# Quantising the feed-forward weights inside the attention turns, batch by batch, in a one-layer transformer kernel

## The chip, the core and the metric

The kernel runs on one core of one Trainium2 chip. TensorE (PE) multiplies, VectorE (DVE), ScalarE (ACT) and GpSimd (POOL) do the rest, and SyncE (SP) issues most of the DMAs. The metric is the device time of one launch in microseconds (us), lower is better.

## What is computed

2 sequences of 1024 tokens, width 512, go through a token lookup with a low-rank addition, causal attention with 16 heads of 32, and a gated feed-forward with 1408 hidden columns, whose weights and inputs are rounded to fp8 row by row. Cut down:

```python
h = tok_w[x] + 2.0 * (lora_A[x] @ lora_B)                  # 2048 rows of 512
q, k, v = split(layernorm(h) @ W_qkv.T)                    # 16 heads of 32
att = softmax(where(causal, q @ k.T / sqrt(32), -inf))
h = h + (att @ v) @ W_out.T
# feed-forward: xr and Wr are reordered by an index, then rounded to fp8 per row
qw = fp8(Wr / w_scale);  w_scale = max|Wr| per row / 448
g, u = qlinear(layernorm(h), w_gate)[:, down_idx], qlinear(layernorm(h), w_up)[:, down_idx]
t = silu(g) * u
h = h + qlinear(t, w_down)
```

## The kernel before

It has three blocks, one behind the other; between two blocks every engine waits for all others.

`prepare` (L128) walks over 26 weight tiles (4 of `w_down`, 128x1408, then 22 of gate and up, 128x512) and, in the same walk, over 16 token tiles of 128 rows. A weight tile takes its row maximum (L379), scale, ScalarE's scaling (L469), three steps on VectorE that make the rounding grid (L397, L400, L403), a subtraction on GpSimd (L341), a turn on TensorE (L519) and a copy (L479). A token tile is gathered by two indirect DMAs from GpSimd (L322), gets its low-rank part (L527, L531), mean and variance (L414, L419), 1/sigma on GpSimd (L332), and is turned (L538) and split into a high and a low part in `xT`, which holds both sequences. The gate and up weights go back to DRAM as bf16; `w_down` is scattered there by `down_idx`.

`attend` (L563) runs eight turns, one for each pair of a sequence and a group of four heads. Turn i scores, weights and adds up for pair i while it prepares pair i+1. The order is written out by hand and is the same on every engine: a turn has 12 steps of 4 slots (`STEPS`, `SLOTS`), and in it the pair of key projections comes first, then query projections in slots 0 and 1, values in 6 and 9, their turns back in 12 and 14, and 48 score tiles from slot 19 on, whose row maxima VectorE takes (L1070). Groups change every second turn (i // 2), so the weight pieces `w` (turn on TensorE L895, high part on ScalarE L994, low part on VectorE L1061) are done ahead of the first turn and in three turns, in slots 15 to 18. All of this goes through three banks `work` (`NB`): piece n waits until piece n-3 has left the bank. ScalarE takes the exponentials (L1021), GpSimd adds them up (L687) and normalises (L858). Each engine works its list in order, so a piece that waits holds all that stands behind it. In the first half turn (ahead of turn 0) only pair 0 is prepared.

`feed` (L1115) first turns `w_out` (L1459, L1292), then pipelines 16 tiles of 128 rows.

```python
    Q_SLOTS = [0, 1]
    V_SLOTS = [6, 9, 12, 14]
    FIRST_SCORES = 19
```

## Time and profile before

| what | us |
|---|---|
| median of 3 runs | 969.47 (968.24 to 970.54) |
| profiled execution, its own time | 967.15 |
| its span, first to last instruction | 965.4 |
| preparation, to the end of the block change | 161.0 |
| first half turn, pair 0 | 161.0 to 219.8 |
| turns 0 to 6 | 219.8 to 662.7 |
| turn 7 and the change of blocks | 662.7 to 715.1 |
| feed | 715.1 to 965.4 |

The stretches are read from where TensorE begins the key pair of each turn. PE is busy 80% of the span, DVE 67%, POOL 53%, ACT 43%. DMAs take little: 77 GB/s on the mean.

### The profile page before, as it was taken

Reading aid. Unit: us, or ns where it says so; the run is one execution under the profiler, and the core shown is the slowest. Engines: PE = TensorE matmul, PEld = TensorE weight load, DVE = VectorE, ACT = ScalarE, POOL = GpSimd, SP = SyncE. Lnnn points to the kernel's source line nnn. Section 1 sums busy time; section 2 is a strip of 40 time slices with the busy share of each in tenths; the row PEclk is TensorE's granted clock in tenths of the full one; section 3 lists DMA queues with packets and bytes.
Section 4 is the critical chain, followed back from the end, with each engine's and each line's share of the span. In section 5 each row is a group of like instructions: output and inputs, shape, how many; then the busy total and the mean of one; then the engine's idle time right before and its main releaser. Section 6 shows DMA issues by size and latency. Waiting matters only on the chain. (4 is left out here: it accounts for less than half of the span.)

```text
span 965.4 us, 12118 instructions
## 1 busy us (share of the span) xinstructions
PE 774.3 (80%) x4197; PEld 449.8 (47%) x4197; DVE 645.7 (67%) x1038; ACT 418.4 (43%) x613; POOL 511.2 (53%) x373
## 2 busy tenths in 40 slices
PE   2545545799989999999999998997948888998864
PEld 0222223566556466565564664654323444454431
DVE  3999995192572852845638538276625999999993
ACT  2333332102524524335354253453615677667753
POOL 3968865103575743947557468474101365565542
PEclk9999996858999999999999999998959899999996
DMA  6324552504205015032070230580032112110000
GB/s 199 87 89 138 158 181 77 131 1 112 54 13 142 1 46 142 12 93 51 14 175 1 64 93 12 142 296 24 7 102 77 34 66 66 55 44 23 22 22 34
DMA packets 43823, 74.74 MB, mean 77 GB/s; under 512 B 9453, under 2 KB 20871, under 8 KB 43639
## 3 DMA queue, kind: packets, MB, share of 16 engines
q1 hardware_dynamic: 38375, 59.85, 20.9%
q0 software_dynamic: 5392, 14.16, 5.8%
q8 instruction: 33, 0.54, 0.3%
q14 instruction: 23, 0.19, 0.1%
HBM read 31.63 MB, written 16.92 MB: 50 GB/s over the span
## 5 line engine op out<-in xcount | busy, mean ns | idle before, releaser
L687 POOL TENSOR_TENSOR attn_probs<-attn_probs 128x2048 f32<-128x2048 f32 (+3 forms) x70 | 227.4, 3248 | 104.2 <-PE attn_outT L931 70.5
L1070 DVE TENSOR_REDUCE attn_part_max<-attn_work 128x1 f32<-128x512 f32 (+3 forms) x384 | 191.9, 547 | 98.8 <-PE attn_work L914 76.3
L1021 ACT ACTIVATE attn_probs<-attn_scoresT 128x1024 f32<-128x1024 f32 (+1 forms) x192 | 151.2, 811 | 132.3 <-PE attn_scoresT L973 103.7
L911 PE MATMUL attn_work<-attn_k_stack,attn_q_stack 96*128 96x512 f32 (+3 forms) x384 | 145.4, 440 | 17.1 <-DVE attn_part_max L1070 8.3
L888 PE MATMUL attn_work<-xT,attn_w 128*128 128x512 f32 x576 | 148.2, 412 | 1.3 <-DVE attn_w L1061 1.3
L970 PE MATMUL attn_scoresT<-attn_q_stack,attn_k_stack 98*128 98x512 f32 (+3 forms) x384 | 125.1, 401 | 4.8 <-DMA attn_q_stack<-attn_max_rows 3.1
L888 PEld LDWEIGHTS attn_work<-xT,attn_w 128*128 128x128 f32 x576 | 111.1, 198 | 31.6 <-issue 8.9
L911 PEld LDWEIGHTS attn_work<-attn_k_stack,attn_q_stack 96*128 96x128 f32 x384 | 77.5, 210 | 78.5 <-issue 41.0
L1453 PE MATMUL feed_gu<-xT,feed_xT 128*128 128x352 bf16 x512 | 84.1, 319 | 25.2 <-DVE feed_gu_sb L1357 25.2
L931 PE MATMUL attn_outT<-attn_probs,attn_v 128*32 128x512 f32 (+3 forms) x768 | 85.5, 518 | 2.4 <-ACT attn_probs L1021 1.1
L970 PEld LDWEIGHTS attn_scoresT<-attn_q_stack,attn_k_stack 98*128 98x128 f32 x384 | 72.8, 200 | 27.1 <-ACT attn_probs L1021 11.1
L1453 PEld LDWEIGHTS feed_gu<-xT,feed_xT 128*128 128x128 bf16 x512 | 48.8, 99 | 58.6 <-DVE feed_gu_sb L1357 33.1
L1056 DVE TENSOR_TENSOR attn_qk<-attn_work,attn_qk 128x512 fp32r<-128x512 f32 x32 | 22.1, 692 | 79.0 <-ACT attn_qk L991 79.0
L531 PE MATMUL prep_lora<-prep_lb,prep_lrowT 16*128 16x512 f32 x32 | 33.1, 1135 | 46.4 <-ACT prep_lrowT L486 46.4
L991 ACT ACTIVATE attn_qk<-attn_work 128x512 fp32r<-128x512 f32 x32 | 19.1, 597 | 106.1 <-PE attn_work L888 106.1
L914 PE MATMUL attn_work<-attn_mask_keys,identb 128*128 128x128 bf16 x256 | 62.1, 245 | 0.0
L1442 PE MATMUL feed_proj<-feed_woT,feed_attn_in 128*128 128x512 f32 x128 | 60.4, 616 | 1.6 <-DVE feed_h L1372 0.9
L1098 DVE RECIPROCAL attn_rdenom<-attn_rdenom 128x128 f32<-128x128 f32 x64 | 57.1, 925 | 6.0 <-ACT attn_rdenom L1041 5.9
L849 POOL TENSOR_TENSOR attn_go<-onesf 128x1 f32<-128x1 f32 x8 | 1.5, 192 | 109.9 <-DVE attn_qk L1056 109.9
L973 PE MATMUL attn_scoresT<-attn_mask_queries,identb 128*128 128x128 bf16 x256 | 58.7, 235 | 0.0
L1357 DVE SCALAR_TENSOR_TENSOR feed_gu_sb<-feed_gu,feed_x_scale,xT 128x1408 f32<-128x1408 f32 x32 | 53.7, 1678 | 4.8 <-PE feed_gu L1453 4.8
L1482 PE MATMUL feed_down<-xT,feed_tT 128*128 128x512 bf16 x176 | 44.6, 406 | 5.4 <-ACT feed_tT L1299 5.4
(117 smaller groups left out, 1183.1 us busy)
## 6 DMA issues: line engine op xcount, KB each, us to landing
attn_q_stack<-attn_qk SPq DMA_DIRECT2D x96, 128.0 KB, 3.2
attn_k_stack<-attn_qk POOLq DMA_DIRECT2D x64, 128.0 KB, 4.7
h_scratch<-prep_hid SPq DMA_DIRECT2D x16, 256.0 KB, 2.0
attn_k_stack<-attn_qk SPq DMA_DIRECT2D x32, 128.0 KB, 3.9
attnT_scratch<-attn_attnT SPq DMA_DIRECT2D x16, 256.0 KB, 2.4
feed_attn_in<-attnT_scratch SPq DMA_DIRECT2D x16, 256.0 KB, 2.8
feed_h_in<-h_scratch SPq DMA_DIRECT2D x16, 256.0 KB, 3.1
out_dram<-feed_y SPq DMA_DIRECT2D x16, 256.0 KB, 2.0
```

What stands on the lines that cost most here:

```text
L687: eng.tensor_tensor(sums_at(s), sums_at(s), probs[:, PROBS_SLOT[s], :, 0:nq], ALU.add).then_inc(probs_added, 1)
L888: mm = pe.matmul(bank[:, :], w[:, y, wp, kc, :], xT[:, xp, kc, b * S + c * C:b * S + (c + 1) * C], start=(m == 0 and kc == 0), stop=(m == ...
L911: mm = pe.matmul(bank[:, 0:nk], q_stack[b][0:3 * HD, h, t * P:(t + 1) * P], k_stack[b][0:3 * HD, h, k0:k0 + nk], start=True, stop=not diag ...
L914: mm = pe.matmul(bank[:, nk - P:nk], identb[:, :], mask_keys[:, :], start=False, stop=True)
L931: mm = pe.matmul(outT[h * HD:(h + 1) * HD, q0 - c * C:q0 - c * C + nq], v[b][:, j, h * HD:(h + 1) * HD], probs[:, PROBS_SLOT[s], h, 0:nq], ...
L970: mm = pe.matmul(scoresT[hp][:, h2, 0:nq], k_stack[b][0:3 * HD + 2, h, j * P:(j + 1) * P], q_stack[b][0:3 * HD + 2, h, q0:q0 + nq], start= ...
L973: mm = pe.matmul(scoresT[hp][:, h2, 0:P], identb[:, :], mask_queries[:, :], start=False, stop=True)
L1021: act.activation(probs[:, PROBS_SLOT[s], hp * 2:hp * 2 + 2, 0:nq], scoresT[hp][:, :, 0:nq], ACT.Exp, scale=SM_SCALE).then_inc(probs_made, 1)
L1070: dve.tensor_reduce(part_max[:, k0 // C, h, t:t + 1], work[u][:, 0:nk], AX_X, ALU.max, negate=True).then_inc(work_free[u], 1)
L1098: dve.reciprocal(rdenom[:, cols], rdenom[:, cols]).then_inc(rdenom_made, 1)
L1442: mm = pe.matmul(proj[:, :], attn_in[:, u, k, :], woT[:, k, :], start=(k == 0), stop=(k == KC - 1))
L1453: mm = pe.matmul(gu[:, k, 0:GC], xT[:, m % 2, kc, :], wguT[:, kc, begin:begin + GC], start=(kc == 0), stop=(kc == KC - 1))
```

## The change

The block `prepare` is gone. Its token part moves to the head of `attend`, split by sequence: tiles 0 to 7, then the key and query projections of pair 0, then tiles 8 to 15. `xT` now holds one sequence; the turned rows of the second wait in `x_next` and are split ("xh") in turn 2. Turns go batch by batch: turns 0 to 3 are the four groups of sequence 0, 4 to 7 those of sequence 1, so the group changes every turn and `w` is loaded, turned and split for each of the eight.

The feed-forward weights become 19 units, done in turns 0 to 6, in slots 2 to 18. A gate/up unit is 128 rows of both matrices (1024 columns together), gathered by `down_idx` with two indirect DMAs from GpSimd, so that nothing is scattered later; a `w_down` tile is two units of 768 and 640 columns. Each unit has row maximum, scale and reciprocal on VectorE; scaling and the grid (absolute value times 2^20) on ScalarE; two fused steps on VectorE in place of three there and one on GpSimd; a turn on TensorE into a `work` bank; a copy to `unit_stage` on ScalarE; a store by SyncE. `w_out` is turned in turn 7 ("o"), where the feed weights and the first four tiles of feed's inputs are loaded too. `feed` therefore starts with its first projection.

In the diff, `late` is a buffer that holds `x_next` and the units' rows, grid and rounded values; the token buffers lie in `probs`, which turn 0 may use only when all tokens are done. The core of it:

```diff
+    UNITS, UNITS_OF, UNIT_COLS = [], [], 0
+    CUT = 6 * P
+    PARTS = [(0, CUT), (CUT, I_FF)]
+    pairs, downs = iter(range(NI)), iter(range(KC))
+    for plan in ("ggg", "ggg", "ggg", "dg", "dg", "d", "d"):
+        first = len(UNITS)
+        for kind in plan:
+            if kind == "g":
+                UNITS.append(("gu", next(pairs), 0))
+            else:
+                n = next(downs)
+                UNITS += [("down", n, 0), ("down", n, 1)]
+        UNITS_OF.append(range(first, len(UNITS)))
+    NU = len(UNITS)
+    assert NU == NI + 2 * KC
+    UNIT_AT = [{"load": -18, "max": 2, "bar": 4, "round": 7, "turn": 10},
+               {"load": -16, "max": 3, "bar": 9, "round": 12, "turn": 15},
+               {"load": 9, "max": 11, "bar": 14, "round": 16, "turn": 18}]
...
+    def token_steps(begin, end):
+
+        for m in range(begin, end + 3):
+            if m == begin:
+                yield from ((None, "la", m), (None, "la", m + 1), (None, "lm", m))
+            if m + 2 < end:
+                yield None, "la", m + 2
+            if m + 1 < end:
+                yield None, "lm", m + 1
+            if begin <= m - 2 < end:
+                yield None, "tt", m - 2
+            if m < end:
+                yield None, "th", m
+                if m + EMBS < NT:
+                    yield None, "tg", m + EMBS
+            if begin <= m - 1 < end:
+                yield None, "tn", m - 1
+            if begin <= m - 3 < end and m - 3 < QT:
+                yield None, "tl", m - 3
+
+    front = ORDER[0][-1]
+    front += [(0, "w", c) for c in range(KC)]
+    front += list(token_steps(0, QT))
...
+    def plan_half(i):
+
+        half, ahead = ORDER[i + 1], i + 1
+        if ahead < TURNS:
+            if i >= 0:
+                half[-1] += [(ahead, "k", c) for c in range(NC)]
+                for slot, c in zip(Q_SLOTS, range(NC)):
+                    half[slot].append((ahead, "q", c))
+            for slot, (kind, c) in zip(V_SLOTS, [(kind, c) for kind in ("v", "vt") for c in range(NC)]):
+                half[slot].append((ahead, kind, c))
+            if ahead + 1 < TURNS:
+                for c in range(KC):
+                    half[W_SLOT + c].append((ahead + 1, "w", c))
+            if ahead == G - 1:
+                for c in range(KC):
+                    half[W_SLOT + c].append((None, "xh", c))
+            for n in range(NSC):
+                half[FIRST_SCORES + n * (NS * SLOTS - 2 - FIRST_SCORES) // NSC].append((ahead, "s", n))
+            half[LAST_SLOT] += [(ahead, "m", a) for a in range(2)]
+        else:
+            half[0].append((None, "feed", 0))
+            for r in range(KC):
+                half[20 + r].append((None, "o", r))
+            half[30].append((None, "feed", 1))
+        if 0 <= i < len(UNITS_OF):
+            for k, at in zip(UNITS_OF[i], UNIT_AT):
+                for stage, slot in at.items():
+                    place = half if slot >= 0 else ORDER[i]
+                    place[slot if slot >= 0 else slot - 1].append((None, "u" + stage, k))
+            if i == len(UNITS_OF) - 1:
+                half[UNIT_AT[1]["turn"] + 2].append((None, "z", 0))
+
+    for i in range(-1, TURNS):
+        plan_half(i)
 
     PROBS_SLOT = [0, 1, 2, 1, 2, 1, 0, 1, 0, 1, 0, 1]
     LAST_STEP = [max(s for s in range(NS) if STEPS[s][0] == c) for c in range(NC)]
@@ -672,9 +376,9 @@
             return before[-1], 0
...
+        def gather_unit(k):
+            _, n, _ = UNITS[k]
+            if k == 0:
+                pool.wait_ge(didx_in, 16)
+            if k >= 2:
+                pool.wait_ge(unit_rounded_made, k - 1)
+            for y, table in enumerate((w_gate, w_up)):
+                pool.indirect_dma_start(
+                    out=unit_rows[:, k % 2, y * D:(y + 1) * D], out_offset=None, in_=table,
+                    in_offset=bass.IndirectOffsetOnAxis(ap=didx[:, n:n + 1], axis=0),
+                ).then_inc(pair_in[k % 2], 16)
+
...
+            elif kind == "ubar":
+                rows = unit_rows[:, c % 2, 0:unit_width(c)]
+                act.wait_ge(unit_rscale_made, scale_tiles(c + (UNITS[c][0] == "down" and UNITS[c][2] == 0)))
+                if UNITS[c][0] == "gu":
+                    for y in range(2):
+                        tile = unit_rows[:, c % 2, y * D:(y + 1) * D]
+                        act.activation(tile, tile, ACT.Copy, scale=row_rscale[:, c % 2, y:y + 1]
+                                       ).then_inc(unit_bar_made, 1)
+                else:
+                    act.activation(rows, rows, ACT.Copy, scale=row_rscale[:, UNITS[c][1] % 2, 0:1]
+                                   ).then_inc(unit_bar_made, 2)
+                act.wait_ge(unit_bar_made, 2 * c + 2)
+                if c >= 1:
+                    act.wait_ge(unit_rounded_made, c)
+                act.activation(unit_grid[:, 0:unit_width(c)], rows, ACT.Abs, scale=SHIFT
+                               ).then_inc(unit_grid_made, 1)
+            elif kind == "uturn":
+                act.wait_ge(work_made, n + 1)
+                if c >= 1:
+                    act.wait_ge(unit_stored, 16 * c)
+                act.activation(unit_stage[:, 0:unit_width(c)], work[u][:, :].bitcast(BF16)[:, 0:unit_width(c)],
+                               ACT.Copy).then_inc(work_free[u], 1)
+            elif kind == "z":
...
+        def round_unit(k):
+
+            N = unit_width(k)
+            grid, rows = unit_grid[:, 0:N], unit_rows[:, k % 2, 0:N]
+            dve.wait_ge(unit_grid_made, k + 1)
+            dve.scalar_tensor_tensor(out=rows, in0=grid, scalar=NORMAL_MIN * 1.5 * SHIFT, in1=rows,
+                                     op0=ALU.max, op1=ALU.subtract).then_inc(unit_sum_made, 1)
+            dve.wait_ge(unit_sum_made, k + 1)
+            if k >= 2:
+                j = k - 2
+                dve.wait_ge(work_made, NUMBER[None, "uturn", j] + 1)
+            dve.scalar_tensor_tensor(out=unit_rounded[:, k % 2, 0:N], in0=grid, scalar=NORMAL_MIN * 1.5 * SHIFT,
+                                     in1=rows, op0=ALU.max, op1=ALU.subtract).then_inc(unit_rounded_made, 1)
+
+        def prepare(i, kind, c, n):
```

**Place 1, ScalarE in turn 0, from the last query projection to the turns back of the values.** `attn_qk` is a query, key or value projection (L1001 the value's), `attn_v` a value turned back, `attn_probs` the exponentials. Before:

```order
96 L991 ACTIVATE attn_qk<-attn_work 128x512
97 L1021 ACTIVATE attn_probs<-attn_scoresT 128x2x384 x2
98 L1001 ACTIVATE attn_qk<-attn_work 128x512
99 L1021 ACTIVATE attn_probs<-attn_scoresT 128x2x256 x2
100 L1001 ACTIVATE attn_qk<-attn_work 128x512
101 L1021 ACTIVATE attn_probs<-attn_scoresT 128x2x128
102 L1005 ACTIVATE attn_v<-attn_work 128x512
103 L1021 ACTIVATE attn_probs<-attn_scoresT 128x2x128
104 L1005 ACTIVATE attn_v<-attn_work 128x512
```

and now, where `late` is the unit's rows (L878) and its grid (L886), `w_rows` the staged copy (L892):

```order
27 L843 ACTIVATE attn_qk<-attn_work 128x512
28 L925 ACTIVATE attn_probs<-attn_scoresT 128x2x384
29 L878 ACTIVATE late<-late,attn_row_rscale 128x512 x2
30 L886 ACTIVATE late<-late 128x1024
31 L925 ACTIVATE attn_probs<-attn_scoresT 128x2x384
32 L853 ACTIVATE attn_qk<-attn_work 128x512
33 L925 ACTIVATE attn_probs<-attn_scoresT 128x2x256 x2
34 L853 ACTIVATE attn_qk<-attn_work 128x512
35 L878 ACTIVATE late<-late,attn_row_rscale 128x512 x2
36 L886 ACTIVATE late<-late 128x1024
37 L892 ACTIVATE w_rows<-attn_work 128x1024
38 L925 ACTIVATE attn_probs<-attn_scoresT 128x2x128
```

Two units' scaling and grid, and the copy of one, now stand among the exponentials.

**Place 2, ScalarE in turn 0, from the last value to the exponentials of step 5.** Before (`attn_w` is a weight piece):

```order
104 L1005 ACTIVATE attn_v<-attn_work 128x512
105 L994 ACTIVATE attn_w<-attn_work 128x3x128
106 L1021 ACTIVATE attn_probs<-attn_scoresT 128x1024
107 L994 ACTIVATE attn_w<-attn_work 128x3x128
108 L1021 ACTIVATE attn_probs<-attn_scoresT 128x1024
109 L994 ACTIVATE attn_w<-attn_work 128x3x128 x2
110 L1021 ACTIVATE attn_probs<-attn_scoresT 128x1024
```

and now:

```order
41 L857 ACTIVATE attn_v<-attn_work 128x512
42 L878 ACTIVATE late<-late,attn_row_rscale 128x512 x2
43 L886 ACTIVATE late<-late 128x1024
44 L846 ACTIVATE attn_w<-attn_work 128x3x128
45 L892 ACTIVATE w_rows<-attn_work 128x1024
46 L925 ACTIVATE attn_probs<-attn_scoresT 128x1024
47 L846 ACTIVATE attn_w<-attn_work 128x3x128
48 L925 ACTIVATE attn_probs<-attn_scoresT 128x1024
49 L846 ACTIVATE attn_w<-attn_work 128x3x128 x2
50 L892 ACTIVATE w_rows<-attn_work 128x1024
51 L925 ACTIVATE attn_probs<-attn_scoresT 128x1024
```

The third unit's scaling stands ahead of the first weight piece, and two copies of units follow.

**Place 3, GpSimd in turn 0, from the key stack on.** Before (`attn_probs` is an addition of exponentials, `attn_attnT` a normalisation):

```order
121 L772 DMA attn_k_stack<-attn_qk 32x1024 x8
122 L687 TENSOR_TENSOR attn_probs<-attn_probs 128x4x384
123 L687 TENSOR_TENSOR attn_probs<-attn_probs 128x4x256
124 L687 TENSOR_TENSOR attn_probs<-attn_probs 128x4x128
125 L687 TENSOR_TENSOR attn_probs<-attn_probs 128x2048 x4
126 L858 TENSOR_TENSOR attn_attnT<-attn_out_copy,attn_rdenom 128x512
```

and now, with the gathers of gate and up rows:

```order
89 L457 DMA attn_k_stack<-attn_qk 32x1024 x8
90 L391 TENSOR_TENSOR attn_probs<-attn_probs 128x4x384
91 L602 DMA late<-in_L_ffn_w_gate_dram,attn_didx 128x512
92 L602 DMA late<-in_L_ffn_w_up_dram,attn_didx 128x512
93 L391 TENSOR_TENSOR attn_probs<-attn_probs 128x4x256
94 L391 TENSOR_TENSOR attn_probs<-attn_probs 128x4x128
95 L391 TENSOR_TENSOR attn_probs<-attn_probs 128x2048 x3
96 L602 DMA late<-in_L_ffn_w_gate_dram,attn_didx 128x512
97 L602 DMA late<-in_L_ffn_w_up_dram,attn_didx 128x512
98 L602 DMA late<-in_L_ffn_w_gate_dram,attn_didx 128x512
99 L602 DMA late<-in_L_ffn_w_up_dram,attn_didx 128x512
100 L391 TENSOR_TENSOR attn_probs<-attn_probs 128x2048
101 L628 TENSOR_TENSOR attn_attnT<-attn_out_copy,attn_rdenom 128x512
```

The third unit's pair of gathers comes behind the first addition; those of the next turn's first two units come in slots 30 and 32.

## Rows read from the trace of the kernel before

**Rows 1.** Busy time by stretch: stretch, length, each engine busy (x instructions), TensorE clock, DMA.

```profile
0.00:161.00 161.00, 71.23 (x245) 34.65 (x245) 134.27 (x236) 53.78 (x112) 108.55 (x111) 0.98 0.45 139
...
191.60:219.80 28.20, 26.61 (x82) 16.93 (x83) 24.98 (x51) 0.00 (x0) 0.00 (x0) 0.50 0.00 1
219.80:285.70 65.90, 61.26 (x360) 38.45 (x358) 33.57 (x67) 25.60 (x38) 37.75 (x20) 0.96 0.25 65
...
415.10:476.10 61.00, 58.04 (x358) 35.44 (x354) 34.54 (x66) 25.43 (x36) 39.03 (x21) 1.00 0.25 62
476.10:541.40 65.30, 61.35 (x371) 37.35 (x367) 36.69 (x70) 26.90 (x40) 39.01 (x21) 0.97 0.28 70
...
662.70:704.10 41.40, 33.91 (x210) 14.24 (x210) 24.60 (x20) 21.37 (x29) 4.46 (x2) 0.86 0.04 14
```

**Rows 2.** Timeline of TensorE in the preparation: start us, us, engine, line, work.

```profile
66.99 0.38 PE L527 MATMUL prep_lturned<-identf,prep_lrow 128*16 128x128 f32 x1
71.48 2.07 PE L531 MATMUL prep_lora<-prep_lb,prep_lrowT 16*128 16x512 f32 x2 [4.12 <-ACT prep_lrowT L486]
73.48 1.11 PE L538 MATMUL prep_turned<-identf,prep_xn 128*128 128x128 f32 x4
```

**Rows 3.** Timeline of GpSimd in the preparation.

```profile
4.46 1.23 POOL L322 DMA_INDIRECT prep_emb<-in_L_tok_weight_dram,prep_tok_ids  x1 [2.57 <-DMA prep_tok_ids<-in_x_dram]
...
61.80 0.77 POOL L332 TENSOR_TENSOR prep_rstd<-prep_var_eps,prep_minus_half 128x1 f32<-128x1 f32 x1
62.75 1.01 POOL L322 DMA_INDIRECT prep_emb<-in_L_tok_weight_dram,prep_tok_ids  x1 [0.19 <-issue]
64.06 0.96 POOL L322 DMA_INDIRECT prep_lrow<-in_L_tok_lora_A_dram,prep_tok_ids  x1 [0.30 <-issue]
```

**Rows 4.** Line L322 alone: what its gathers need to land.

```profile
DMA to landing us min/median/max: 2.6/3.5/6.5
```

**Rows 5.** Timeline of TensorE around the turns: key pair cold and warm, second score tile.

```profile
219.83 8.07 PE L888 MATMUL attn_work<-xT,attn_w 128*128 128x512 f32 x24
...
415.10 5.73 PE L888 MATMUL attn_work<-xT,attn_w 128*128 128x512 f32 x24
...
506.33 0.39 PE L911 MATMUL attn_work<-attn_k_stack,attn_q_stack 96*128 96x256 f32 x1 [0.90 <-DVE attn_w L1061]
```

**Rows 6.** Timelines of ScalarE and VectorE, the turn from 476.1.

```profile
490.55 1.51 ACT L1021 ACTIVATE attn_probs<-attn_scoresT 128x768 f32<-128x768 f32 x2
...
497.60 0.60 ACT L1001 ACTIVATE attn_qk<-attn_work 128x512 f32<-128x512 f32 x1 [5.54 <-DMA attn_k_stack<-attn_qk]
...
490.64 0.69 DVE L1056 TENSOR_TENSOR attn_qk<-attn_work,attn_qk 128x512 fp32r<-128x512 f32 x1 [2.76 <-ACT attn_qk L991]
```

**Rows 7.** Groups by line: busy us, mean ns of one, idle before.

```profile
L1390 DVE SCALAR_TENSOR_TENSOR feed_t_bar<-feed_t_grid,feed_t_bar 128x1408 f32<-128x1408 f32 x16 | 25.9, 1616 | 4.2 <-ACT feed_t_grid L1308 4.2
L1422 DVE TENSOR_REDUCE feed_t_max<-feed_t 128x1 f32<-128x1408 f32 x16 | 25.9, 1620 | 0.6
L1308 ACT ACTIVATE feed_t_grid<-feed_t_bar 128x1408 f32<-128x1408 f32 x16 | 22.0, 1377 | 0.5
L469 ACT ACTIVATE prep_scaled<-prep_gu_rows,prep_row_rscale 128x512 f32<-128x512 f32 x22 | 15.8, 719 | 3.2 <-POOL prep_rounded L341 3.2
L1299 ACT ACTIVATE feed_tT<-feed_turned 128x1408 bf16<-128x1408 bf16 x16 | 21.2, 1327 | 5.1 <-PE feed_turned L1470 5.1
```

**Rows 8.** Busy time by stretch, 2 us each: TensorE clock behind a wait.

```profile
508.00:510.00 2.00, 2.00 (x9) 0.92 (x11) 1.63 (x4) 1.77 (x3) 0.00 (x0) 0.53 0.00 0
```

**Rows 9.** Timeline of GpSimd in the last turn: one normalisation beside VectorE's additions.

```profile
695.45 3.19 POOL L858 TENSOR_TENSOR attn_attnT<-attn_out_copy,attn_rdenom 128x512 f32<-128x512 f32 x1 [25.68 <-DVE attn_rdenom L1098]
708.21 1.26 POOL L858 TENSOR_TENSOR attn_attnT<-attn_out_copy,attn_rdenom 128x512 f32<-128x512 f32 x1 [9.57 <-DVE attn_rdenom L1098]
```

**Rows 10.** Timeline of TensorE where feed begins.

```profile
715.06 3.65 PE L1459 MATMUL feed_gu<-identf,w_rows 128*128 128x128 f32 x16 [10.99 <-PEq L103]
719.39 5.56 PE L1442 MATMUL feed_proj<-feed_woT,feed_attn_in 128*128 128x512 f32 x8 [0.69 <-ACT feed_woT L1292]
```

More of the change, by code:

```diff
@@ L94, in build, with parts @@
-        for k in range(2):
-            for y in range(2):
-                to, begin = D + (2 * k + y) * half, D + y * I_FF + k * half
-                feed_loads.append((srow[:, to:to + half], scales[:, begin:begin + half]))
-        feed_loads.append((feed_weights[3], w_out.rearrange("(t p) n -> p t n", p=P)))
-        w_qkv_groups = w_qkv.rearrange("(y g p) n -> y g p n", y=3, p=P)
+        def parts(words, *sizes):
+            ends = list(itertools.accumulate(sizes, initial=0))
+            assert ends[-1] <= 2 * KC * S
+            return [words[:, i:j] for i, j in zip(ends, ends[1:])]
@@ new lines, in attend, with unit_width, wait_unit @@
+    NU = len(UNITS)
[3 more added lines that the diff above has]
+               {"load": 9, "max": 11, "bar": 14, "round": 16, "turn": 18}]
+    def unit_width(k):
+        kind, _, part = UNITS[k]
+        return WIDE if kind == "gu" else PARTS[part][1] - PARTS[part][0]
+    def wait_unit(eng, k):
+        before = [j for j in range(k % 2, k + 1, 2) if UNITS[j][0] == UNITS[k][0]]
+        if UNITS[k][0] == "gu":
+            eng.wait_ge(pair_in[k % 2], 32 * len(before))
+        else:
+            eng.wait_ge(down_in[k % 2], 16 * len(before))
@@ new lines, in attend @@
+    front = ORDER[0][-1]
+    front += [(0, "w", c) for c in range(KC)]
+    front += list(token_steps(0, QT))
+    front += [(0, kind, c) for kind in "kq" for c in range(NC)]
+    front += list(token_steps(QT, NT))
+    def plan_half(i):
[28 more added lines that the diff above has]
+                half[UNIT_AT[1]["turn"] + 2].append((None, "z", 0))
@@ L878, in prepare @@
+        def prepare(i, kind, c, n):
+            if kind in ("la", "lm", "tt"):
+                token(kind, c)
+                return
+            if n is None:
+                return
+            bank = work[n % NB]
             if n >= NB:
-                pe.wait_ge(work_free[u], n // NB)
-            if kind in "qkv":
+                pe.wait_ge(work_free[n % NB], n // NB)
+            if kind in ("q", "k", "v"):
                 y = "qkv".index(kind)
-                if kind == "k" and c == 0 and b == 0:
-                    freed(pe, *(NUMBER[i - 1, piece] for piece in WEIGHTS))
+                if kind == "k" and c == 0:
+                    freed(pe, *(NUMBER[i, "w", k] for k in range(KC)))
+                    if i == G:
+                        pe.wait_ge(x1_hi, KC)
+                        pe.wait_ge(x1_lo, KC)
+                if i == 0:
+                    tiles = (c + 1) * C // P
+                    pe.wait_ge(x_hi, tiles)
+                    pe.wait_ge(x_lo, tiles)
@@ L898, in prepare @@
                 if c == 0:
[L899 removed]
+                    freed(pe, *(NUMBER[i, "v", k] for k in range(NC)))
                 for t in range(4):
```

1090 lines of the change are left out of this document (478 added, 612 removed).

## The prediction

> **What bounds the kernel now.** I read the busy time by stretch first, then the timeline of each engine inside one stretch. The stretches differ in kind. In the preparation VectorE is busy 134.3 of 161.0 us and GpSimd 108.6, TensorE only 71.2: VectorE's list sets its end [rows 1]. In a turn TensorE is busy 58.0 of 61.0 us, VectorE 34.5, ScalarE 25.4 [rows 1]: TensorE's list sets the length. A turn that also makes a weight piece set takes 65.3 instead of 61.0 [rows 1]. The first half turn's scores run at half of TensorE's clock, 0.50 of full, which is 1.2 GHz, for 28.2 us [rows 1]. Feed's last part is VectorE's chain and isn't touched. So the change takes work off an engine in the stretch that it bounds, and puts it where VectorE and ScalarE have half of their time free. The question is whether that time lies where the units stand.
>
> **The front.** Before, turn 0 starts at 219.8 [rows 1]. Now:
> - GpSimd's first gather starts at 4.46 as before [rows 2]; eight stand ahead of the identity's bf16 copy, for which TensorE waits. From one gather to the next 1.25 to 1.3 pass (62.75 to 64.06 [rows 2]): TensorE starts at 14.8. Twelve turns of weights, 3 us, and the first token's low-rank part ends at 21.
> - A token then costs GpSimd 0.3 + 0.77 + 1.01 + 0.96 and gaps of 0.5 between [rows 2], 3.6 in all; TensorE 0.38 + 2.07 + 1.11 = 3.56 [rows 3]; and the loop over the gather of the third tile after it (1.6 on VectorE, 1.1, two issues 2.3, 3.5 to land [rows 4], 0.4 + 2.07) is 10.4 for three. Three things near 3.5 don't mesh fully, so I take 3.8. Token 7 is added up at 21 + 7 x 3.8 = 47.6, and its split ends 5.4 later, at 53.
> - Four projections: 48 matmuls at 5.73 for 24 warm, 8.07 cold [rows 5]: 12.6, to 65.6. Tokens 8 to 15: 3.2 + 7 x 3.8 + 5.4, to 100.8. Two value projections 5.7, their turns back 1.1, weight pieces 4: 111.5.
> - 48 score tiles. VectorE alone is busy 25.0 of 28.2 [rows 1]. With no long idle ahead the clock should be up: 27. Turn 0 starts at 138.5, **81 earlier**, and its key pair should take 5.7 instead of 8.07: **2 more**. Bounds: 3.5 a token and no other gap gives 134, 5.0 gives 155.
>
> **The turns: weight pieces.** Six turns make them in place of three: 3 x 4.3 = **+12.9** [rows 1].
>
> **The turns: units.** I follow a turn with three gate/up units, in us from its start, against the turn from 476.1. The row reduction of 1024 is 1024/1408 of 1.62, 1.2; a fused step 1.2; the grid 1.0; the two scalings of 512 0.72 each with overlap, 1.35; the staged copy 1.0 [rows 7].
> - VectorE is free at 15.2, after the last query's low part (490.64 + 0.69 [rows 6]). Unit 0's maximum and scales are there at 16.9, unit 1's at 18.5.
> - ScalarE does unit 0's scaling and grid at 16.9 to 19.3, with the second exponential of step 1 behind it. In the row it waits 5.54 for the key stack and takes the value at 21.5 (497.60 [rows 6]); this hole covers unit 0, which costs nothing. Without the hole it would cost 2.4.
> - GpSimd may gather unit 2 only when unit 0 is rounded, at 21.9. Two issues, 3.5 to land: 27, its scales 29.1. VectorE's list has that maximum ahead of unit 1's rounding, so this ends at 31.6, though ScalarE had its grid at 26.4.
> - TensorE, which comes to unit 1 at 27.9, waits until 31.6. ScalarE has unit 2's grid at 31.8, then the high part of weight piece 0, the copy of unit 1, the exponentials of step 4, piece 1; VectorE rounds unit 2 behind the low part of piece 1, 35.6 to 38.1. TensorE turns it and comes to the second score tile at 39.5. In the row that stands at 30.2 (506.33 [rows 5]): **9.2 later**. Of it under 3.3 is TensorE's own work, since 8 bf16 turns can't take more than the 1.11 of four f32 ones [rows 3]; the rest is two waits of 3.7 and 2.9. What comes behind is bound by TensorE, so nothing catches up.
> - After a wait of 0.90 [rows 5] the next rows show the clock at 0.53 [rows 8], the lower level. Longer waits make a longer dip: 1.0 more a turn.
> - VectorE's fused steps meet GpSimd's additions. A normalisation takes 3.19 beside VectorE's additions and 1.26 alone [rows 9], 1.93 more. I take 1.5 a turn.
>
> The Trainium skill says more on that ("SBUF — State Buffer", section Who interferes with whom): a VectorE instruction with two SBUF inputs and a GpSimd instruction that reads SBUF shut each other out, and the later one waits for all of the other. By that rule a rounding that comes just behind one of the long additions loses 4.5, and five turns lose 22 instead of 7.5; the trace's 3.19 against 1.26 agrees in kind.
>
> That is 11.7 for a turn of three gate/up units; three of them: **+35.1**. With two halves of `w_down` the first two units are shorter (0.95 and 0.8 for the scaling), 10.5; two turns: **+21**. The second sequence's split in turn 2 adds four copies of 1.0 on ScalarE and four subtractions of 1.2 on VectorE ahead of the scores, of which about half is behind other waits: **+4.5**. Turns 5 and 6 have two units and no late gather: **+6.3** together. The gathers in slots 30 and 32 put 2 x 2.5 on GpSimd in turns 0 and 1, where it has some 5 us until the next turn's denominators: nothing, 2 a turn if that cover is gone. The weights' loads sit behind slot 18, far ahead of their use: nothing.
>
> **The end.** `w_out` is turned in turn 7, where TensorE is busy 33.9 of 41.4 [rows 1]: hidden. Feed's first projection stood at 719.39, behind 715.06 [rows 10]; it moves up 4.3 but starts colder: **-3**. The feed loads, SyncE's list at turn 7's head, have 41 us for some 6 MB.
>
> **Sum.** -81 - 2 + 12.9 + 35.1 + 21 + 4.5 + 6.3 - 3 = -6.2, on the profiled execution's 967.15, of which 965.4 is span: 961.0. The median of the runs is 2.3 above that execution: 963.3.
>
> **Rivals.**
> - *The waits fall away.* If gathers land earlier and ScalarE's hole is larger than read, a unit costs TensorE's own work only: 19 x 1.1 = 21 in place of 67. 963 - 46 = 917; half of it 940. For it: VectorE and ScalarE have 26 and 35 us free in a turn. Against it: unit 2's chain is serial over four engines.
> - *The clock stays down (slower).* Behind two waits of some 3 us TensorE runs at 1.2 GHz into the scores. In the first half turn it stayed at 0.50 for all 28.2 us of scores [rows 1]. If it stays down 12 us longer in each of five turns, that is 6 each, 30 in all: 993. It decides from 1.3 us more a turn, since 6.2 / 5 is then gone. Against it: the row's dip ended, with work piled up. The Trainium skill names this pattern ("TensorE: Matmul & The Clock Gate", section HAM oscillation): a wait in every round lets the clock fall in every round. By it all five turns would pay; the row at 0.53 agrees.
> - *The tokens are slower.* At 5.3 a token, three engines waiting in a ring as in the preparation, the front takes 21 more: 984.
> - *It doesn't do what it says*: the order shows all pieces where the text has them; none.
>
> **How the numbers follow.** Forecast as computed, 963.3, own range 945 to 980: 0.57. Waits fall away: 0.16. Clock: 0.17. Tokens: 0.10. The forecast's case lies on both sides of no change (969.5), 0.39 faster, 0.07 same, 0.11 slower. So faster by over 0.2%, about what a measurement here can tell, 0.55; same 0.07; slower 0.38. The range 928 to 990 leaves out the lower part of the second case and the upper of the third.
>
> **What would show it.** Turn 0's key pair near 138; turns 0 and 1 of 77, turn 2 of 82, 3 and 4 near 76, 5 near 69, 6 near 64; in each, ScalarE's copy of the first value still waiting for the stack, TensorE waiting for unit 1's and unit 2's rounding, the second score tile 39 us in. Tokens 3.8 apart. Turns under 70 make the first rival right; a clock share under 0.90 in turns 0 to 4 the second. What would make all of it wrong is a wait that no row shows, such as gathers slowed by the stacks beside them.

## The result, and the profile after

| what | us |
|---|---|
| before, median of 4 runs | 968.86 (967.96 to 970.54) |
| changed kernel, median of 4 runs | 989.43 (987.29 to 995.45) |
| ratio | 1.022, 95% interval 1.017 to 1.027 |
| forecast | 963.3, range 928 to 990 |
| span of the profiled execution, before and after | 965.4 and 986.7 |

The kernel became 2.2% slower where 0.6% faster was forecast. (In the prediction two group numbers are exchanged: what it cites of GpSimd in the preparation stands in [rows 3], what it cites of TensorE there in [rows 2].)

Busy time by stretch of the changed kernel, as in [rows 1]. Each turn is cut where TensorE turns the negated row maxima (some 0.3 us ahead of the cut used before); the first row is the front, the next seven are turns 0 to 6, the last is turn 7 with the change of blocks.

```profile
0.00:132.20 132.20, 99.85 (x297) 56.61 (x297) 76.38 (x137) 22.52 (x49) 55.31 (x92) 0.67 0.42 115
132.20:214.10 81.90, 66.57 (x374) 42.37 (x375) 50.92 (x80) 35.17 (x50) 43.86 (x26) 0.88 0.32 81
214.10:299.00 84.90, 68.61 (x391) 42.51 (x391) 54.31 (x84) 36.40 (x52) 46.14 (x27) 0.88 0.32 82
299.00:385.10 86.10, 69.35 (x391) 42.92 (x391) 56.18 (x88) 40.35 (x56) 42.34 (x23) 0.87 0.30 77
385.10:463.60 78.50, 65.87 (x386) 40.59 (x386) 49.45 (x83) 34.73 (x50) 41.81 (x23) 0.91 0.31 82
463.60:542.50 78.90, 66.65 (x386) 41.15 (x386) 49.44 (x83) 34.84 (x50) 41.80 (x23) 0.89 0.32 81
542.50:616.00 73.50, 65.87 (x378) 39.75 (x378) 48.42 (x78) 31.42 (x46) 40.20 (x21) 0.93 0.26 66
616.00:685.40 69.40, 62.56 (x367) 37.77 (x367) 46.56 (x74) 30.01 (x43) 40.15 (x21) 0.95 0.24 59
685.40:740.07 54.67, 33.46 (x226) 15.70 (x227) 27.89 (x24) 23.88 (x34) 5.75 (x4) 0.79 0.52 183
```

The front is 87.4 us shorter (219.6, where the same cut lies before, to 132.2). Turns 0 to 6 take 553.2 us, 110.1 more than the 443.1 before. Two things show in the rows: TensorE's idle time (length less busy) is 15 to 17 us in the turns of three gate/up units, where a turn before had 3.0 [rows 1]; and its busy time in them is 66.6 to 69.4 where it was 58.0, at a granted clock of 0.87 or 0.88 instead of 1.00. (Against the turn of before that also makes weight pieces, the nearer one, it is 3.9 of idle time, 61.4 busy and a clock of 0.97 [rows 1].)

Where it idles: timeline of TensorE in turn 0 (and the end of turn 0), start, us, and in brackets the idle time ahead.

```profile
158.72 0.61 PE L753 MATMUL attn_work<-identb,late 128*128 128x128 bf16 x8 [0.76 <-DVE late L1017]
...
168.31 1.01 PE L753 MATMUL attn_work<-identb,late 128*128 128x128 bf16 x8 [6.36 <-DVE late L1017]
...
175.03 1.01 PE L753 MATMUL attn_work<-identb,late 128*128 128x128 bf16 x8 [2.21 <-DVE late L1017]
...
176.15 0.56 PE L740 MATMUL attn_work<-attn_k_stack,attn_q_stack 96*128 96x256 f32 x1
...
214.12 0.59 PE L765 MATMUL attn_work<-identf,attn_neg_max_parts 128*32 128x128 f32 x2 [4.21 <-DVE attn_neg_max_parts L1068]
```

These are the turns of units 0, 1 and 2, the second score tile, and the negated maxima. TensorE waits for VectorE's rounding (L1017) ahead of all 19 units, 56.6 us in all by the page. The second score tile stands 43.6 us behind the key pair (132.51); 39.5 was forecast, 30.2 is the row of before.

What VectorE did: its timeline in turn 0, and under it GpSimd's.

```profile
148.79 1.21 DVE L988 TENSOR_REDUCE attn_row_max<-late 128x2 f32<-128x1024 f32 x1
...
152.90 1.22 DVE L1011 SCALAR_TENSOR_TENSOR late<-late 128x1024 f32<-128x1024 f32 x1 [0.98 <-ACT late L886]
154.16 4.41 DVE L1017 SCALAR_TENSOR_TENSOR late<-late 128x1024 bf16<-128x1024 f32 x1
164.16 1.22 DVE L988 TENSOR_REDUCE attn_row_max<-late 128x2 f32<-128x1024 f32 x1 [5.58 <-DMA late<-in_L_ffn_w_up_dram,attn_didx]
...
165.70 1.21 DVE L1011 SCALAR_TENSOR_TENSOR late<-late 128x1024 f32<-128x1024 f32 x1
166.94 1.23 DVE L1017 SCALAR_TENSOR_TENSOR late<-late 128x1024 bf16<-128x1024 f32 x1
```

```profile
153.71 3.78 POOL L391 TENSOR_TENSOR attn_probs<-attn_probs 128x1536 f32<-128x1536 f32 x1 [7.27 <-ACT attn_probs L925]
158.85 1.03 POOL L602 DMA_INDIRECT late<-in_L_ffn_w_gate_dram,attn_didx  x1 [1.36 <-DVE late L1017]
160.19 0.97 POOL L602 DMA_INDIRECT late<-in_L_ffn_w_up_dram,attn_didx  x1 [0.30 <-issue]
```

The second fused step of unit 0 takes 4.41 us; the same step of unit 1 takes 1.23. GpSimd's addition ran from 153.71 to 157.49, and the step ended 1.08 behind it, 3.2 late. Then unit 2's gather can start, lands at 164.1, and unit 1's rounding, whose grid on ScalarE had been there since 160.1, stands on VectorE behind unit 2's maximum, which waits 5.58 for this landing. The same pattern stands in every turn with units: the slow step takes 4.41 or, with `w_down`, 4.14 in all seven; the wait for the landing is 5.6 to 7.3 in the five turns that have a late gather.

### The profile page after: what moved, and what is told of

Its sections match the earlier page's. It is cut to its first block and busy times, and to the rows that moved or that the text cites. A ratio compares the mean times of both kernels' runs of the same rounds, so it can differ in the third digit from the quotient of the medians.

```text
span 986.7 us, 11863 instructions
## 1 busy us (share of the span) xinstructions
PE 798.6 (81%) x4245; PEld 466.4 (47%) x4245; DVE 668.2 (68%) x987; ACT 441.9 (45%) x623; POOL 469.9 (48%) x356
## 5 line engine op out<-in xcount | busy, mean ns | idle before, releaser
L740 PE MATMUL attn_work<-attn_k_stack,attn_q_stack 96*128 96x512 f32 (+3 forms) x384 | 151.5, 456 | 11.2 <-DVE attn_part_max L1055 8.3
L716 PE MATMUL attn_work<-xT,attn_w 128*128 128x512 f32 x576 | 154.5, 423 | 0.0
L821 PE MATMUL attn_scoresT<-attn_q_stack,attn_k_stack 98*128 98x512 f32 (+3 forms) x384 | 137.7, 433 | 7.7 <-ACT attn_probs L925 5.6
L740 PEld LDWEIGHTS attn_work<-attn_k_stack,attn_q_stack 96*128 96x128 f32 x384 | 81.8, 221 | 77.0 <-issue 40.5
L1425 PE MATMUL feed_gu<-late,feed_xT 128*128 128x352 bf16 x512 | 85.6, 322 | 24.3 <-DVE feed_gu_sb L1327 24.3
L778 PE MATMUL attn_outT<-attn_probs,attn_v 128*32 128x512 f32 (+3 forms) x768 | 88.9, 537 | 1.4 <-ACT attn_probs L925 1.1
L821 PEld LDWEIGHTS attn_scoresT<-attn_q_stack,attn_k_stack 98*128 98x128 f32 x384 | 78.3, 217 | 24.3 <-ACT attn_probs L925 14.2
L1425 PEld LDWEIGHTS feed_gu<-late,feed_xT 128*128 128x128 bf16 x512 | 49.5, 100 | 58.3 <-DVE feed_gu_sb L1327 31.7
L1414 PE MATMUL feed_proj<-late,xT 128*128 128x512 f32 x128 | 61.2, 622 | 16.2 <-PEq L95 15.4
L753 PE MATMUL attn_work<-identb,late 128*128 128x128 bf16 x132 | 13.6, 261 | 56.6 <-DVE late L1017 56.6
```

Of the source, the lines that this page charges most:

```text
L716: mm = pe.matmul(bank[:, :], w[:, y, wp, kc, :], xT[:, xp, kc, c * C:(c + 1) * C], start=(m == 0 and kc == 0), stop=(m == 2 and kc == KC - 1))
L740: mm = pe.matmul(bank[:, 0:nk], q_stack[u][0:3 * HD, h, t * P:(t + 1) * P], k_stack[u][0:3 * HD, h, k0:k0 + nk], start=True, stop=not diag ...
L778: mm = pe.matmul(outT[h * HD:(h + 1) * HD, q0 - c * C:q0 - c * C + nq], v[i % 2][:, j, h * HD:(h + 1) * HD], probs[:, PROBS_SLOT[s], h, 0: ...
L821: mm = pe.matmul(scoresT[hp][:, h2, 0:nq], k_stack[u][0:3 * HD + 2, h, j * P:(j + 1) * P], q_stack[u][0:3 * HD + 2, h, q0:q0 + nq], start= ...
L1414: mm = pe.matmul(proj[:, :], attn_in[:, u, k, :], woT[:, k, :], start=(k == 0), stop=(k == KC - 1))
L1425: mm = pe.matmul(gu[:, k, 0:GC], xT[:, m % 2, kc, :], wguT[:, kc, begin:begin + GC], start=(kc == 0), stop=(kc == KC - 1))
```

## The experiments

The units cost 89 us. The first two experiments split this by leaving parts of the units out, the next four move the suspected waits one at a time, and the last ones move the whole chain. That is the order of the argument; in time e1, e2, e3 and e4 came first, then e5 to e8, then e9 to e11.

### Only the turns of the units (e2_turned_only)

```diff
                 for stage, slot in at.items():
+                    if stage != "turn":
+                        continue
...
-                pe.wait_ge(unit_rounded_made, c + 1)
+                pe.wait_ge(ones_made, 4)
...
+        dve.memset(late[:, 3 * WIDE:4 * WIDE], 1.0).then_inc(ones_made, 1)
+        dve.memset(all_scales[:, :], 0.01).then_inc(ones_made, 1)
```

> The units' loads, maxima, scalings and roundings are left out; a tile filled once is turned 19 times by TensorE, copied by ScalarE and stored, as before. The output is not the reference's. Theory 'waits' (queue and port): TensorE's idle time ahead of the units' turns, 56.6 us in all, goes, and so do the 2.7 us at the ends of turns 0 and 1, and part of the lower clock: 989 - 56.6 - 5.4 - 7 = 920. Rival 'own work': the time stays above 960, since all of TensorE's own work for the units is still there.

Measured: 919.78 us (913.98 to 922.04), 0.948 of before (0.943 to 0.953). The forecast of "waits" holds, "own work" falls: without loads, maxima, scalings and roundings 70 us are gone. The output is wrong, so this is a price and not a way to do it.

### Only the stores (e8_stored_only)

```diff
-    BANKED = ("w", "k", "q", "v", "vt", "s", "m", "uturn", "z", "o")
+    BANKED = ("w", "k", "q", "v", "vt", "s", "m", "z", "o")
...
-            sp.dma_start(to, unit_stage[:, 0:unit_width(k)].rearrange("p (k c) -> p k c", c=P)
+            sp.dma_start(to, unit_rounded[:, 0, 0:unit_width(k)].rearrange("p (k c) -> p k c", c=P)
```

> As e2_turned_only, and the turns on TensorE and ScalarE's copies are left out too: only SyncE's 19 stores, from a tile filled once, are left of the units. The output is not the reference's. Against e2_turned_only it prices TensorE's own share of the units, 19 times about 0.6 us, and the small waits of some 2 us a turn behind ScalarE's copies: 920 - 11 - 8 = 901. Rival 'clock': if the lower clock in the turns comes from the units, the mean clock goes from 0.91 to 0.93 or more and another 10 us go, 890.

Measured: 902.7 us (902.6 to 906.5), 0.932 of before (0.929 to 0.935), as forecast; the rival "clock" (890, with a mean clock of 0.93 or more) falls, the mean clock is 0.898. Busy time by stretch, turns 0, 1, 2 and 6:

```profile
132.00:199.60 67.60, 63.65 (x351) 39.31 (x351) 33.36 (x65) 25.94 (x38) 37.86 (x20) 0.91 0.31 75
199.60:265.10 65.50, 61.56 (x367) 37.35 (x367) 36.66 (x69) 27.04 (x40) 39.02 (x21) 0.97 0.32 82
265.10:336.00 70.90, 64.14 (x366) 38.40 (x367) 41.47 (x73) 30.91 (x44) 38.99 (x21) 0.93 0.31 75
...
532.80:596.00 63.20, 60.22 (x356) 36.44 (x356) 34.58 (x65) 25.68 (x37) 39.03 (x21) 0.97 0.27 65
```

This run prices the rest of the change. A turn with weight pieces takes 65.5, as the row of before says (65.3 [rows 1]); turn 2, with the second sequence's split, 5.4 more. Turns 0 to 6 take 464.0 here, 20.9 more than before. The units' 89.2 (553.2 - 464.0) divide so, from idle and busy time of the seven turns in the three kernels:

| part of the units' cost, turns 0 to 6 | us |
|---|---|
| TensorE's own turns, and small waits for ScalarE's copies (e2 less e8: 481.4 - 464.0) | 17.4 |
| more idle time of TensorE (87.7 - 34.8) | 52.9 |
| the same matmuls longer, at the lower clock (465.5 - 446.6 busy) | 18.9 |

This rests on one profiled execution of each kernel. The 465.5 is steady, as the same sum is 464.3 in e1_swap and 466.1 in e9_early_gathers; of e2_turned_only the profiled run was the slowest of four, and the fastest was 8 us shorter, so the first row may be some us too large and the other two too small.

### The third unit's maximum behind the second's rounding (e1_swap)

```diff
-               {"load": 9, "max": 11, "bar": 14, "round": 16, "turn": 18}]
+               {"load": 9, "max": 13, "bar": 14, "round": 16, "turn": 18}]
```

> One number is changed: VectorE takes the third unit's maximum behind the second unit's rounding (slot 13 for 11), no longer ahead of it. Theory 'the queue' (the changed kernel is slow because VectorE's list holds unit 1's rounding behind a maximum that waits 5.6 to 7.3 us for unit 2's gather): TensorE's wait for unit 1 falls from 6.4 to 7.6 us to about 0.6, its wait for unit 2 grows from about 2 to about 4, and the second score tile comes some 4.4 earlier in five turns: 989 - 22 = 967. Rival 'the port' (VectorE's rounding of unit 0, which takes 4.4 us beside GpSimd's addition and 1.2 alone, sets the chain): the gather's landing isn't moved, so the end of the chain isn't either: within 3 us of 989. Rival 'own work' (TensorE's own turns of the units and the lower clock cost most): same.

Measured: 984.06 us (983.61 to 989.33), 1.018 of before (1.013 to 1.023). That is 5 us below the changed kernel, with overlapping intervals, and far from the 967 of theory "the queue"; the rivals' "within 3 us of 989" is missed too, by 2. TensorE in turn 1:

```profile
244.79 0.61 PE L753 MATMUL attn_work<-identb,late 128*128 128x128 bf16 x8 [0.83 <-DVE late L1017]
...
252.39 0.90 PE L723 MATMUL attn_work<-identf,w_rows 128*128 128x128 f32 x3 [5.67 <-DVE attn_w L1030]
257.08 1.01 PE L753 MATMUL attn_work<-identb,late 128*128 128x128 bf16 x8 [2.37 <-DVE late L1017]
```

The wait ahead of unit 1 fell from 7.55 us (turn 1 of the changed kernel) to 0.83, and one of 5.67 came up ahead of the weight pieces: their high part on ScalarE stands behind unit 2's scaling, which waits for the same landing. The wait moved one item down the list, as it would if the landing sets the turn.

### Scaling behind the weight pieces too (e5_scaling_behind_pieces)

```diff
-               {"load": 9, "max": 11, "bar": 14, "round": 16, "turn": 18}]
+               {"load": 9, "max": 14, "bar": 18, "round": 18, "turn": 20}]
```

> As the changed kernel with the third unit's maximum behind the second unit's rounding, and now also its scaling, rounding and turn behind the four weight pieces (slots 18, 18 and 20). In the run with the maximum alone moved, TensorE's wait went from unit 1 to weight piece 1, 5.7 us, because piece 0's copy on ScalarE stands behind unit 2's scaling. Theory 'lists in order' : that wait goes (5 turns by 5.7), unit 2's rounding now delays VectorE's first score maxima by its own 2.4 us and its turn waits some 2: 984 - 5 x 3 = 969. Rival 'the gather's landing sets the turn whatever the order': 984 stays.

Measured: 979.46 us (977.52 to 981.24), 1.010 of before (1.007 to 1.013): some 5 below e1_swap, a third of the 15 expected. TensorE in turn 1:

```profile
251.90 0.90 PE L723 MATMUL attn_work<-identf,w_rows 128*128 128x128 f32 x3 [2.79 <-DVE attn_w L1030]
259.82 0.79 PE L740 MATMUL attn_work<-attn_k_stack,attn_q_stack 96*128 96x512 f32 x1 [3.50 <-DVE attn_part_max L1055]
```

Neither theory gave the number, so the landing isn't the whole of it. Unit 2 now stands in front of VectorE's first row maxima, and TensorE waits 3.50 us for these.

### The addition beside the rounding, on VectorE (e3_vector_add)

```diff
-            if s < NS and slot == 2 and STEPS[s][1] > 0 and not added_by_vector(i):
+            if s < NS and slot == 2 and STEPS[s][1] > 0 and not added_by_vector(i) and s != 1:
                 add_probs(pool, i, s)
...
-            if s < NS and slot == 2 and STEPS[s][1] > 0 and added_by_vector(i):
+            if s < NS and slot == 2 and STEPS[s][1] > 0 and (added_by_vector(i) or s == 1):
                 add_probs(dve, i, s)
```

> The addition of score step 1 (128 x 1536) is made by VectorE in every turn instead of GpSimd; the sum is the same. Theory 'the port': unit 0's second fused step falls from 4.4 to 1.2 us, and the gather behind it starts 1.6 to 3.2 earlier (VectorE now has the addition of 1.6 in its list), so five turns gain 1.6 to 3 each: 989 - 12 = 977. Theory 'the queue' alone, with the port as a bystander: the gather's start moves by under 1 us, and the time stays within 4 us of 989. If the addition's 1.6 us on VectorE is what counts, it is slower.

Measured: 979.10 us (972.4 to 980.3, 10 runs), 1.011 of before (1.008 to 1.013), 10 below the changed kernel where "the port" said 12. VectorE in turn 1, the addition and unit 0's two steps:

```profile
238.50 1.76 DVE L391 TENSOR_TENSOR attn_probs<-attn_probs 128x1536 f32<-128x1536 f32 x1 [1.72 <-ACT attn_probs L925]
240.17 1.22 DVE L1011 SCALAR_TENSOR_TENSOR late<-late 128x1024 f32<-128x1024 f32 x1
241.43 1.22 DVE L1017 SCALAR_TENSOR_TENSOR late<-late 128x1024 bf16<-128x1024 f32 x1
```

With no addition on GpSimd beside it the step takes 1.22 instead of 4.41, though VectorE does 1.76 more. In all five turns with a late gather it is back at its short time; in turns 5 and 6 it still takes 3.02.

### The next turn's gathers early (e9_early_gathers)

```diff
-    UNIT_AT = [{"load": -18, "max": 2, "bar": 4, "round": 7, "turn": 10},
-               {"load": -16, "max": 3, "bar": 9, "round": 12, "turn": 15},
+    UNIT_AT = [{"load": -32, "max": 2, "bar": 4, "round": 7, "turn": 10},
+               {"load": -28, "max": 3, "bar": 9, "round": 12, "turn": 15},
```

> The changed kernel with the gathers (or loads) of the next turn's first two units in slots 16 and 20 of the turn for 30 and 32; nothing else moves. In the changed kernel turns 0 and 1 end with a wait of 4.2 us ahead of the turn of the negated maxima, the other turns with 1.54, and VectorE's 32-column steps there take 2.2 and 1.1 us for 0.46 and 0.19. Theory: the four gather issues (4.9 us) push GpSimd's last additions of the turn beside these steps. With the gathers early both waits are 1.54 and the time is 989 - 2 x 2.7 = 984. Rival 'the steps are slow for another reason': 989, waits of 4.2 remain. If gathers in slot 16 hold up an addition or the third unit's landing: slower than 989.

Measured: 980.81 us (979.78 to 983.11, 5 runs), 1.0125 of before (1.0105 to 1.0145), 8.6 below the changed kernel. VectorE's small step at the end of turn 0 in the changed kernel, and then in this one:

```profile
210.39 2.19 DVE L1062 TENSOR_TENSOR attn_neg_max<-attn_part_max 128x32 f32<-128x32 f32 x1
```

```profile
210.99 0.46 DVE L1062 TENSOR_TENSOR attn_neg_max<-attn_part_max 128x32 f32<-128x32 f32 x1
```

Both waits of 4.2 are now 1.5, as expected; that is 5.4 of the 8.6. The four gather issues had pushed GpSimd's last additions beside these steps. The other 3.2 aren't assigned: single turns differ by some us between executions with the clock.

### The whole chain at the turn's head (e4_head)

```diff
+    UNIT_AT = [{"load": -32, "max": -1, "bar": -1, "round": None, "turn": 2},
+               {"load": -28, "max": -1, "bar": 1, "round": 2, "turn": 6},
+               {"load": 2, "max": 6, "bar": 7, "round": 9, "turn": 15}]
```

`None` puts a stage behind the key projections, ahead of slot 0.

> Only slots of the units are moved: maxima of units 0 and 1 at the end of the turn before, unit 0 scaled and rounded before the first scores of the turn, unit 1 in its slots 1 and 2, so that the third unit's gather can start in slot 2; the next turn's first two units are gathered in slots 16 and 20. Both theories of waits: TensorE finds each unit rounded when it comes to it, the turns of three gate/up units fall from 83 to about 70, and the time is 989 - 50 = 939. If ScalarE's scaling of unit 1, 2.4 us in its slot 1, holds up the second query half and the exponentials, some 3 us a turn are given back: 955. Rival 'own work': over 970.

Measured: 959.23 us (955.89 to 962.11), 0.990 of before (0.987 to 0.994). That is 1% faster than before, but 20 short of 939; the give-back is larger and elsewhere. ScalarE in turn 1, and then SyncE's queue:

```profile
235.96 1.02 ACT L893 ACTIVATE w_rows<-attn_work 128x1024 bf16<-128x1024 bf16 x1 [6.03 <-DMA wguT_scratch<-w_rows]
```

```profile
225.10 7.78 SPq L458 DMA_DIRECT2D attn_q_stack<-attn_qk  x12
232.93 4.64 SPq L489 DMA_DIRECT2D wguT_scratch<-w_rows  x2
```

Unit 1's copy needs the one staging tile, which unit 0's store leaves late, because that store is issued behind twelve issues of the query stack. Unit 2's scaling and two exponentials stand behind the copy, and TensorE waits 5.33 to 6.23 us for them in the five turns with three units.

### The chain at the head, unit 1 turned later (e6_head_later_turn)

```diff
+    UNIT_AT = [{"load": -32, "max": -1, "bar": -1, "round": None, "turn": 2},
+               {"load": -28, "max": -1, "bar": 1, "round": 2, "turn": 10},
+               {"load": 2, "max": 6, "bar": 10, "round": 11, "turn": 16}]
```

> As e4_head, with unit 1 turned in slot 10 for 6, unit 2 scaled, rounded and turned in slots 10, 11 and 16. In e4_head ScalarE waited 6.0 us for the store of unit 0 out of the one staging tile: the store is issued only behind SyncE's twelve issues of the query stack (7.8 us), and two exponentials stood behind the wait. Theory: this wait goes in five turns and the time is 959 - 5 x 5 = 934, close to e2_turned_only (920). If unit 2's gather and its scaling are late then, TensorE waits in slot 16 and the time is 945 to 955.

Measured: **933.59 us** (932.68 to 934.32), 0.963 of before (0.960 to 0.965), as forecast: 3.7% faster than the kernel before and 5.6% faster than the changed one. Busy time by stretch, turns 0, 1 and 6:

```profile
132.80:204.60 71.80, 64.19 (x375) 40.41 (x375) 47.69 (x80) 35.36 (x50) 45.21 (x26) 0.93 0.36 92
204.60:279.40 74.80, 66.49 (x391) 40.98 (x391) 51.20 (x84) 36.53 (x52) 46.44 (x27) 0.91 0.35 93
...
568.60:631.80 63.20, 59.44 (x366) 36.02 (x367) 39.95 (x74) 29.59 (x43) 39.52 (x21) 1.00 0.27 65
```

The same units, instruction for instruction, cost 35.0 us over the seven turns (499.0 - 464.0) instead of 89.2. TensorE's waits for roundings are 9.8 us in all instead of 56.6.

The same kernel, executed once more, stands under e7_head_vector_add (the label names an edit that it doesn't have).

> A single look at the same kernel as e6_head_later_turn, for the spread of its waits from one execution to the next: the same places and lengths within 0.3 us, the time within 4 us of it.

934.24 us, one execution. Turns 0 to 6 take 72.4, 74.8, 78.0, 71.5, 71.4, 68.5, 63.4, within 0.6 of the lengths in e6_head_later_turn (0.3 was expected).

### Two edits on top (e10_head_vector_add, e11_and_split_early)

e10 takes the edit of e3 on top of e6; e11 has this too, and:

```diff
                 for c in range(KC):
-                    half[W_SLOT + c].append((None, "xh", c))
+                    half[11 + c].append((None, "xh", c))
```

> As e6_head_later_turn, with the addition of score step 1 on VectorE as in e3_vector_add. In e6_head_later_turn a VectorE instruction on 128 x 2 numbers takes 2.3 us beside GpSimd's addition, and unit 2's second fused step 2.2 to 3.3. Theory 'the port': the small step is short again, but unit 2's scaling waits for slot 10 on ScalarE anyway, so little of it reaches TensorE: 934 - 5 x 0.8 = 930. If VectorE's 1.76 us of addition stands in the way of the low parts: 936.

> As e10_head_vector_add, with the second sequence's split (four copies on ScalarE, four subtractions on VectorE) in slots 11 to 14 of turn 2 for 15 to 18, ahead of the weight pieces. The turn with the split is 5.4 us longer than its neighbours where no unit is made (e8_stored_only). If it is the mixing with the weight pieces that costs, slots 11 to 14, where TensorE waits for unit 2 anyway, take half of it: 2.5 us less than e10_head_vector_add. If it pushes unit 2's rounding later by its own 4 us: the same time or up to 2 more.

Measured: e10 935.92 us (933.88 to 940.69), 0.967 of before (0.964 to 0.970), the same as e6 within 0.3%. In e6 the second fused steps of units 0 and 1 take 1.2 us or less already, since no addition stands beside them, so the edit has little left to gain: TensorE's waits for roundings are 9.2 us instead of 9.8. (Unit 2's step is 2.2 in both; the 3.3 in the expectation stands in no row.) e11 944.07 us (943.15 to 949.04), 0.975 (0.972 to 0.979), 8 slower than e10 where at most 2 were expected: turn 2 went from 78.1 to 80.9. The turns behind it, whose list isn't changed, went up too (turn 3 from 71.3 to 74.6, at a clock of 0.91 instead of 0.95). Why these did is open.

## Why the prediction was wrong

In its own steps, in us:

| step | forecast | measured |
|---|---|---|
| front | -81 | -87.4 |
| warm key pair in turn 0 | -2 | 0 (7.98 against 8.07) |
| weight pieces | +12.9 | +13.5 (65.5 against 61.0, three turns) |
| second sequence's split | +4.5 | +5.4 |
| rest of turns 0 to 6 (464.0 - 443.1, less the two rows above) | 0 | +2.0 |
| units, in turns 0 to 6 (35.1 + 21 + 6.3) | +62.4 | +89.2 |
| end | -3 | -1.4 |
| sum | -6.2 | +21.3 |

- **The front** was right in its mechanism and 6 short in size. TensorE starts at 14.26 (14.8 said); tokens come 3.4 apart, not 3.8: their turns stand at 29.3, 32.6, 36.0 and 39.4 on TensorE. The loss between three near-equal loops that I added wasn't there. The third loop was also added up wrongly: its terms (1.6 + 1.1 + 2.3 + 3.5 + 0.4 + 2.07) give 11.0 for three tokens, 3.7 each, and not 10.4. The rival of slow tokens falls.
- **The warm key pair** missed. TensorE was busy for 28 us of scores ahead of it, but at a granted clock of 0.55 (104 to 132 us), as in the first half turn of before. My reason, "with no long idle ahead the clock should be up", failed; the scores took 28.3 all the same, 27 said.
- **Weight pieces and split** were priced from rows of before and held (e8_stored_only).
- **The units** are the step that failed: 26.8 too low, which turned -6 into +21. The chain itself was right, item by item: the ScalarE hole that covers unit 0, the gather behind unit 0's rounding, unit 2's maximum ahead of unit 1's rounding, TensorE waiting for units 1 and 2. But the wait ahead of unit 1, forecast at 3.7, was 6.4 to 7.6 in the five turns with a late gather, that ahead of unit 2, forecast at 2.9, was 1.2 to 4.4, and the clock fell further. Three sizes were wrong; how the 26.8 divide among them was not measured, as their effects overlap:
  - *The port.* I took 1.5 us a turn for VectorE beside GpSimd, from the row of 1.93 more [rows 9], and put it at no place. It stands on the chain: 3.2 in every turn, because the second fused step comes just behind GpSimd's addition and waits for all of it. The prediction quoted this from the Trainium skill ("SBUF — State Buffer", section Who interferes with whom: a VectorE instruction with two SBUF inputs and a GpSimd instruction that reads SBUF shut each other out) and gave 22 for five turns by it; the sum went by the row of a normalisation instead. By that rule, the trace agrees: the step ended 1.08 us behind the addition. Taking the addition away gave back 10 us (e3_vector_add), net of the 1.8 a turn that VectorE then does itself.
  - *The cover on GpSimd.* The gathers in slots 30 and 32 were costed at nothing, "2 a turn if that cover is gone". It was gone: 2.7 in each of turns 0 and 1, again as small steps of VectorE beside additions (e9_early_gathers). In turns 1 to 4 a normalisation of 2.0 to 2.25 us came between the addition and the late gather too, which turn 0 doesn't have, and which the one turn that I followed did not count.
  - *The clock.* I gave it 1.0 a turn, from a wait of 0.90 [rows 8]. With waits of 6 to 7 us it was 2.7 a turn, 18.9 in all (e2_turned_only against the changed kernel). That agrees in kind with the Trainium skill ("TensorE: Matmul & The Clock Gate", section HAM oscillation: a wait in every round lets the clock fall in every round), which put this rival into the prediction. The rival "the clock stays down" has its sign and its price, 993, near the result, but not its mechanism: in turn 1 the clock is 0.67 from 261 to 270 and 0.98 from 270 to 299, so it is back for most of the scores, and the added idle time is nearly three times as much as the 18.9 (52.9).

Turn 1 of the changed kernel: GpSimd from the addition's end to the late gather, and then the stretches with the clock.

```profile
241.02 2.25 POOL L628 TENSOR_TENSOR attn_attnT<-attn_out_copy,attn_rdenom 128x512 f32<-128x512 f32 x1
243.43 1.05 POOL L602 DMA_INDIRECT late<-in_L_ffn_w_gate_dram,attn_didx  x1 [0.16 <-issue]
```

```profile
261.00:270.00 9.00, 9.00 (x39) 4.58 (x39) 4.80 (x10) 4.21 (x6) 2.98 (x1) 0.67 0.18 51
270.00:299.00 29.00, 23.49 (x150) 12.62 (x148) 25.93 (x46) 8.79 (x12) 27.37 (x12) 0.98 0.16 46
```

- **The end.** Feed's first projection is 2.0 us nearer to the start of turn 7 (54.7 against 56.7), and feed 0.6 longer. `w_out`'s turning, 4.3 us, did go, but from the last store's issue to feed's first instruction 10.0 us pass (730.08 to 740.03), where 5.5 did before (709.49 to 715.02). What makes the change of blocks longer wasn't tried; no DMA moves data from 734 to 738.
- **The rival "the waits fall away"** (917, half of it 940) was wrong for this order. Another order comes near its half-way case: e6_head_later_turn is at 934. Its 917 was itself added up too low: the "67" that it takes 21 from counts the 4.5 of the second sequence's split; from 62.4 it gives 922. The row "VectorE and ScalarE have 26 and 35 us free in a turn" was true; VectorE's free time at the turn's head, between the low parts of keys and queries, was not where the slots had put the units.

## What to carry to other kernels

In a hand-ordered program, price work that is put into free time by its longest chain over the engines, and write down what stands in each list behind every item that can wait: moving one item of it (e1_swap) only moved the wait to the next. What paid was to start the chain where the engines are free and nothing in the lists needs them yet, with its gathers a turn ahead. And follow each turn that differs, not one of them: normalisations, gathers and additions met differently in turns 0, 1 and 2.
